# Waiting for the low half at a Down tile's fifth matmul, a new order of the last step's tiles, and low parts of the last group in other places

## The edit

- `down`: the four matmuls on the high half of a hidden tile wait for that half alone, and the two on the low half wait for the low half.
- Last step: TensorE puts the Down tiles of the step before one place later (none after the first half's `m1`), and all four of its own tiles follow all its products, in the order 0, 2, 1, 3, so that the accumulators of chunk 0 are complete after two of them. The last tile finishes accumulator 0 first. VectorE makes the low halves in that order, and `take` of the last group waits for each accumulator by itself.
- Last group: on GpSimd the low parts of B11 (from VectorE), B21, B22, T1 and T4 and the difference T3 move among the weight parts of the step before, and ScalarE makes the high parts of B22 and T1 earlier.

```diff
             def weights(n):
                 combine(n)
+                if n == FIRST[3]:
+                    for i in (B11, B21):
+                        low_t(3, i)
                 low_a1(n, 0)
                 low_a22(n)
                 low_a1(n, 1)
+                if n == FIRST[3]:
+                    pool.wait_ge(*x_ready(3, 1, 1))
+                    nc.gpsimd.tensor_tensor(t_f(T3 - T1), x_block(1, 1, 1), x_block(1, 0, 1), ALU.subtract
+                                            ).then_inc(t_ok[T3], 1)
                 if n:
                     low_dn(n - 1)
                 low_s(n, 0)
+                if n == FIRST[3]:
+                    for i in (B22, T1):
+                        low_t(3, i)
                 if n:
                     low_s(n, 1)
+                if n == FIRST[3]:
+                    low_t(3, T4)
...
             for n in range(NSB):
-                if n == FIRST[3]:
-                    low_t(3, T4)
-                    low_t(3, B22)
                 if n + 1 < NSB:
                     weights(n + 1)
-                if n == FIRST[3] - 1:
-                    pool.wait_ge(*x_ready(3, 1, 1))
-                    nc.gpsimd.tensor_tensor(t_f(T3 - T1), x_block(1, 1, 1), x_block(1, 0, 1), ALU.subtract
-                                            ).then_inc(t_ok[T3], 1)
                 if n == NSB - 1:
                     low_dn(n)
-                if n == FIRST[3] - 1:
-                    low_t(3, B21)
-                    low_t(3, T1)
...   (ScalarE, step n)
                 nonlinear(n, 1)
                 if n + 1 < NSB:
                     high_a1(n + 1, 1)
+                if n == FIRST[3] - 1:
+                    high_t(3, B22)
                 nonlinear(n, 2)
...
                 if n + 1 < NSB:
                     seed(2 * n + 2)
+                if n == FIRST[3] - 1:
+                    high_t(3, T1)
                 high_h(n, 1)
...
                 if n == FIRST[3] - 1:
-                    for i in (T3, T1, T4, B22):
+                    for i in (T3, T4):
                         high_t(3, i)
...   (TensorE)
-                pe.wait_ge(hlo_ok, 4 * n + i + 1)
-                for m in range(KD):
+                def high_part(m):
                     for w in (dn_lo, dn_hi):
                         nc.tensor.matmul(acc[2 * m + c][:, :], w[:, n % 2, u, m * P:(m + 1) * P], h_hi[:, t, :],
                                          start=first and w is dn_lo, stop=False, skip_group_check=True)
-                for m in range(KD):
-                    mm = nc.tensor.matmul(acc[2 * m + c][:, :], dn_hi[:, n % 2, u, m * P:(m + 1) * P], h_lo[:, t, :],
-                                          start=False, stop=(n == LAST[group] and i >= 2), skip_group_check=True)
-                mm.then_inc(down_mm, 1)
+                def low_part(m):
+                    if m == 0:
+                        pe.wait_ge(hlo_ok, 4 * n + (LOW_TURN_LAST[i] if n == NSB - 1 else i) + 1)
+                    return nc.tensor.matmul(acc[2 * m + c][:, :], dn_hi[:, n % 2, u, m * P:(m + 1) * P],
+                                            h_lo[:, t, :], start=False, stop=(n == LAST[group] and i >= 2),
+                                            skip_group_check=True)
+                pe.wait_ge(hhi_ok, 4 * n + i + 1)
+                high_part(0)
+                if n == NSB - 1 and i == 3:
+                    low_part(0).then_inc(last_m0, 1)
+                    high_part(1)
+                else:
+                    high_part(1)
+                    low_part(0)
+                low_part(1).then_inc(down_mm, 1)
...
-                    down(n - 1, 2 * a + 1)
+                    down(n - 1, 2 if n == NSB - 1 and a == 1 else 2 * a + 1)
                     m7(j)
                     m5(j)
                     if j + 1 < 2 * NSB:
                         m1(j + 1)
-                    if a == 0:
+                    if n == NSB - 1:
+                        if a == 1:
+                            down(n - 1, 3)
+                    elif a == 0:
                         down(n - 1, 2)
                     else:
                         down(n, 0)
                     m4(j)
                     m3(j)
-            for i in range(1, 4):
+            for i in LAST_ORDER:                 # (0, 2, 1, 3)
                 down(NSB - 1, i)
...   (VectorE)
-                dve.wait_ge(down_mm, 4 * LAST[group] + 3 + c)
+                if group < 3:
+                    dve.wait_ge(down_mm, 4 * LAST[group] + 3 + c)
+                elif c == 0:
+                    dve.wait_ge(down_mm, 4 * LAST[group] + 2)
                 for m in range(KD):
+                    if group == 3 and c == 1:
+                        dve.wait_ge(down_mm if m else last_m0, 4 * (LAST[group] + 1) if m else 1)
...
-                    low_t(3, B11)                # step FIRST[3] - 1
...
-                low_h(n, 1)
+                if n < NSB - 1:
+                    low_h(n, 1)
...
             add_c12(2 * NSB - 1)
+            low_h(NSB - 1, 2)
             gate(NSB - 1, 3)
-            low_h(NSB - 1, 2)
+            low_h(NSB - 1, 1)
             low_h(NSB - 1, 3)
```

More of the change, by code:

```diff
@@ L32 @@
 TILE_CHUNK = (0, 0, 1, 1)
+LAST_ORDER = (0, 2, 1, 3)
+LOW_TURN_LAST = (0, 2, 1, 3)
 def cond_residual_stack(nc, x, cond, w_base, b_base, lora_a, lora_b, l1_w, l1_mask, l1_bias,
@@ L191, in cond_residual_stack @@
         out_ok = [sem(f"out_ok{n}") for n in range(2)]
+        last_m0 = sem("last_m0")
         stored = sem("stored")
```

## What the kernel has to compute

```python
x = x + _L0_cond_ref(...)                  # base weights and LoRA, mixed by cond
x = x + _L1_cond_ref(...)                  # masked weights, summed with cond
x = x + sum_e w_e * down_e(gelu(gate_e(x)) * up_e(x))      # L2: shared + top 2 of 8
...
up   = einsum('bsd,bhd->bsh', x, w_up[argmax]) + b_up      # L3
gate = einsum('bsd,bhd->bsh', x, w_gate[argmax]) + b_gate
x = x + einsum('bsh,bdh->bsd', silu(up) * gate, w_down[argmax]) + b_down
```

## Baseline

| what | value |
|---|---|
| time, median of 3 | 471.43 us (471.41 to 471.56) |
| the profiled execution: time, span | 471.27 us, 469.3 us |
| TensorE matmul busy | 456.0 us, 97% of the span |
| VectorE, ScalarE, GpSimd busy | 78%, 70%, 66% |
| granted TensorE clock, mean | 0.998 |

### One profiled run, no edit

How to read it: one execution, slowest core, us unless ns; L and a number is a source line. 1 busy time by engine, 2 the same in 40 slices (tenths; PEclk the granted TensorE clock), 3 DMA queues, 4 the chain that set the end, 5 groups by cost and what they waited for, 6 DMA issues and landing times.

```text
span 469.3 us, 6355 instructions
## 1 busy us (share of the span) xinstructions
PE 456.0 (97%) x2032; PEld 374.3 (80%) x2032; DVE 367.1 (78%) x464; ACT 328.8 (70%) x622; POOL 309.2 (66%) x305
## 2 busy tenths in 40 slices
PE   7889999999999999999999999999999999998995
PEld 6677888888888888888888888888888888785874
DVE  5997576888877676668868888777768787899876
ACT  6558566777777666776668777776667767887652
POOL 4768567667776677566676677666675676769710
PEclk9999999999999999999999999999999999999999
DMA  8910040165400754004031040220400000000043
GB/s 259 383 54 1 0 135 1 40 160 72 135 1 6 191 74 135 0 1 136 1 91 44 1 134 1 69 67 1 134 0 1 1 1 1 1 1 0 0 78 103
DMA packets 58976, 29.52 MB, mean 63 GB/s; under 512 B 40384, under 2 KB 53312, under 8 KB 58944
## 3 DMA queue, kind: packets, MB, share of 16 engines
q1 hardware_dynamic: 56320, 28.47, 21.9%
q10 hardware_dynamic: 2624, 0.66, 0.6%
HBM read 27.02 MB, written 2.10 MB: 62 GB/s over the span
## 4 chain that ended last, share of the span: by engine, by line
PE 86%; DVE 8%; issue 3%; DMA 1%; POOL 1%; ACT 0%; SPq 0%; DVEq 0%; POOLq 0%
PE bank L864 21%; PE bank L811 18%; PE bank L805 18%; PE bank L807 18%; PE bank L867 10%; PE bank L760 1%; DVE g_f L1099 1%; DMA l_nat<-in_L_cond_weight_dram 1%; DVE bank L963 1%; DVE h_lo L1106 1%; DVE t_lo L1057 1%; POOL t_lo L451 1%; DVE t_lo L1017 1%; PE bank L877 0%; DVE x_f L1034 0%
## 5 line engine op out<-in xcount | busy, mean ns | idle before, releaser
L811 PE MATMUL bank<-t_lo,gu_hi 128*128 128x512 f32 x392 | 152.9, 390 | 0.6 <-POOL t_lo L451 0.6
L805 PE MATMUL bank<-t_hi,gu_hi 128*128 128x512 f32 x392 | 153.0, 390 | 0.0
L807 PE MATMUL bank<-t_hi,gu_lo 128*128 128x512 f32 x392 | 152.5, 389 | 0.0
L1106 DVE TENSOR_TENSOR h_lo<-g_f,h_hi 128x512 fp32r<-128x512 f32 x112 | 113.5, 1014 | 36.5 <-ACT h_hi L602 36.4
L602 ACT ACTIVATE h_hi<-g_f 128x512 fp32r<-128x512 f32 x112 | 70.2, 630 | 44.6 <-DVE g_f L1094 33.8
L441 POOL TENSOR_TENSOR gu_lo<-s_f,gu_hi 128x512 fp32r<-128x512 f32 x56 | 75.0, 1340 | 23.2 <-ACT gu_hi L557 23.2
L864 PE MATMUL bank<-h_hi,dn_lo 128*128 128x512 f32 x224 | 87.8, 392 | 2.4 <-DVE h_lo L1106 2.4
L864 PE MATMUL bank<-h_hi,dn_hi 128*128 128x512 f32 x224 | 87.2, 389 | 0.0
L811 PEld LDWEIGHTS bank<-t_lo,gu_hi 128*128 128x128 f32 x392 | 73.6, 188 | 17.1 <-POOL t_lo L451 1.5
L805 PEld LDWEIGHTS bank<-t_hi,gu_hi 128*128 128x128 f32 x392 | 73.6, 188 | 15.9 <-DVE m_lo L1027 0.5
L807 PEld LDWEIGHTS bank<-t_hi,gu_lo 128*128 128x128 f32 x392 | 73.6, 188 | 15.1
(11 more groups left out here) (117 smaller groups left out, 603.5 us busy)
## 6 DMA issues: line engine op xcount, KB each, us to landing
raw_gu<-n_L_cond_skill_gate_dram SPq DMA_DIRECT2D x8, 512.0 KB, 4.2
raw_gu<-in_L_cond_skill_up_dram SPq DMA_DIRECT2D x8, 512.0 KB, 5.6
raw_dn<-n_L_cond_skill_down_dram SPq DMA_DIRECT2D x8, 512.0 KB, 6.4
l_nat<-in_L_cond_weight_dram SPq DMA_DIRECT2D x8, 256.0 KB, 4.6
x_nat<-in_x_dram SPq DMA_DIRECT2D x4, 512.0 KB, 6.1
raw_dn<-_L_cond_shared_down_dram SPq DMA_DIRECT2D x4, 512.0 KB, 6.7
raw_gu<-_L_cond_shared_gate_dram SPq DMA_DIRECT2D x3, 512.0 KB, 4.2
raw_gu<-in_L_cond_shared_up_dram SPq DMA_DIRECT2D x3, 512.0 KB, 5.1
```

What stands on the lines that cost most here:

```text
L805: nc.tensor.matmul(bank[:, :], gu_hi[:, n % 2, a, w, :], t_hi[b][:, t, :], start=start, stop=False, skip_group_check=True)
L807: nc.tensor.matmul(bank[:, :], gu_lo[:, n % 2, a, w, :], t_hi[b][:, t, :], start=False, stop=False, skip_group_check=True)
L811: nc.tensor.matmul(bank[:, :], gu_hi[:, n % 2, a, w, :], t_lo[b][:, t, :], start=False, stop=True, skip_group_check=True).then_inc(made, 1)
L1106: nc.vector.tensor_tensor(h_lo[:, t, :], g_f[:, t, :], h_hi[:, t, :].bitcast(F32), ALU.subtract).then_inc(hlo_ok, 1)
```

## Expected

TensorE was taken to bound the kernel, so only its idle time could be won: 1.0 + 0.8 + 1.7 + 0.7 = 4.2 us, less 0.3 us, giving 471.4 - 3.9 = 467.5 us, range 466.4 to 469.2.

## Timing with the edit

Change in run time: -0.59%.

The changed kernel took 468.61 us (median of 8 runs, 467.88 to 470.1), beside 471.43 us for the kernel before in the same comparison. The ratio is 0.9941 with a 95% interval of 0.9929 to 0.9954: 0.6% or 2.8 us faster. The runs of the changed kernel spread over 2.2 us, so differences of a few tenths are read from the traces here (one execution of each kernel) and not from the times.

What follows compares the result with a forecast made beforehand.

Steps and rivals of the forecast that it cites:

- The split wait, 1.0 us at the start of the last group: Start of the last group: with the low half needed only at the fifth matmul, four matmuls run in the longest wait; 1.0 us.
- The moved low parts, 0.8 us more in the same stretch: Start of the last group: waits on GpSimd's low part and smaller gaps mostly go, as GpSimd works a step earlier; 0.8 us.
- The idle time of the last step, 1.7 us: Last step: with four Down tiles after the products, the activation chain hides behind the first, ready one; 1.7 us won.
- The final additions, 0.7 us: End of the last step: only one final addition, instead of two, follows the last matmul; 0.7 us won.
- The 0.3 us taken off for copies that must keep up with one tile less: Last step: one less tile between the first products, where copies must now keep up; 0.3 us deducted from the gain.

## Afterwards

### Why the prediction was right, and which of its steps failed

**The cause of the gain.** The kernel became 2.8 us faster because TensorE, which issues a matmul every 0.23 us and bounds the kernel, lost its waits on the low halves of hidden tiles: 0.89 us at the start of the last group (from the product at 420.95 us to the first product after the next three Down tiles), 1.66 us from there to the transposes, most of it in the last step, and 0.31 us before the last group. The split wait (a Down tile's first four matmuls wait for the high half alone) and the new order of the last step's tiles make it: with these two alone, and the low parts of the last group in their old places, the kernel's ratio to the kernel before was 0.9941, the same as with the whole change; with the split wait alone undone 1.8 of the 2.9 us that the trace shows from 46 us on were lost. The prediction (467.5 us, 3.9 us won) had the direction and the main cause, and the measured 468.61 us lies in its range; it was 1.1 us too hopeful, in two of its four terms.

**The split wait, 1.0 us at the start of the last group: right in its mechanism, and in its size partly by balance.** The prediction held that four matmuls run during the longest wait for a low half. With the split wait and without the moved low parts, the stretch there went from 13.25 to 12.37 us, 0.88 us. In the changed kernel the tile that had begun at 432.72, after a gap of 1.28 us, begins right behind the product ahead of it. But the 0.88 us are a net: ahead of three Down tiles gaps of 2.2 us went (0.4, 0.4 and 1.4 with the slow matmul behind each), and about 1.4 us came back as other waits, most of them for VectorE's work. The prediction counted the longest of the three gaps here and nothing of what came back.

**What it did not count: 0.31 us before the last group.** From TensorE's 201st matmul to the product at 420.95 us every kernel with the split wait took 374.23 us, the kernel before 374.53.

**The moved low parts, 0.8 us more in the same stretch: this step failed.** It held that the waits on GpSimd's low parts go once GpSimd makes them a step earlier. They did go, but the stretch takes 12.36 us with the moves and 12.37 without. VectorE and GpSimd together are the limit in this stretch: from 421 to 434 us VectorE was busy for 12.8 of 13 us before and after, GpSimd for 12.6 before and 12.9 after, and each slows the other. Against the kernel with the low parts in their old places, the moves took away a gap of 0.35 us (for the low part of B21) and one of 0.36 us (for a hidden tile's low half), and made the gaps for VectorE's low parts of T2 and T3 longer (B21, T2 and T3 are among the seven t tiles), from 0.46 to 0.65 us and from 0.09 to 0.55 us: what GpSimd gave earlier, VectorE gave later. VectorE began T2's low part at 424.57 in place of 424.07, since its work ahead of it ran beside the moved GpSimd work (the combination T4 took 1.23 us, 0.77 before), and the subtraction itself took 1.78 us beside a GpSimd one of 1.75 us. When GpSimd was made to wait for it, it took 0.68 us and the stretch shrank by 0.43 us; the next stretch grew by as much. The Trainium skill has a rule for this in "SBUF — State Buffer", section "Who interferes with whom": GpSimd and VectorE share a pair of ports, and the sharing is an exclusive lock. The trace agrees, in that the two take turns: GpSimd's subtraction ended at 425.80 (424.05 + 1.75), VectorE's at 426.35, GpSimd's next at 427.49 and VectorE's next at 428.05, so that VectorE's ended 0.55 us after GpSimd's each time (alone it takes 0.68) and GpSimd's 1.14 us after VectorE's (alone 1.30). A VectorE addition with one input in PSUM took its usual 0.68 us beside a GpSimd subtraction.

**What the moves do win.** Without them a gap of 0.4 us opened in the step after, 0.42 us over the whole stretch: GpSimd came late to the last step's weight combinations, ScalarE waited 1.06 us for them, and TensorE for ScalarE's next copy. The kernel before had no such gap, because its TensorE was 0.9 us slower to get there. So the moves do not bring time themselves; they keep GpSimd ahead of a TensorE that the split wait made faster. In the times of the runs this 0.4 us could not be told from nothing.

**The idle time of the last step, 1.7 us: right.** The prediction wanted the activation chain of the last tiles hidden behind four tiles that follow the products. The stretch up to the transposes lost 1.66 us, close to the sum of the gaps that were there (0.93 and 0.48 us, and 0.11 us behind each). It takes both parts: with the old order of the last step and the split wait 0.90 us were won, since the low half of one tile still came 0.5 us late for its fifth matmul; with the new order and waits for the low half ahead of the tile, 0.98 us.

**The final additions, 0.7 us: this step failed too.** It held that the kernel ends sooner with one addition fewer behind the last matmul, and that copies, transposes and the store follow as before. The last addition did end 0.66 us earlier relative to the first transpose (0.95 in place of 1.61 us behind it). Of that 0.41 us reached the last copy: with the additions out of the way, the 16 transposes take 1.91 us in place of 2.32. And of the 0.41 us only 0.09 reached the end, because the last four stores are the limit there. The first of them is issued 1.48 us after the first transpose in both kernels (464.58 - 463.10, 462.02 - 460.54), and from its first packet on the data of all four, 1.05 MB, take 2.99 us before and 2.91 us with the change (351 and 360 GB/s), with the 16 DMA engines busy for 90% or more of most of that time. So the last copy, being earlier, only waits longer for its store: 3.44 us from the last copy to the end, in all four kernels with the new order 3.44 to 3.45, and 3.11 us in the two without.

**The 0.3 us taken off for copies that must keep up with one tile less: not needed.** TensorE shows no gap above 0.02 us between 431 us and the transposes in the changed kernel.

The terms as measured from the product at 420.95 us on: 0.88 for the split wait, about 0 for the moves at that place, 1.66 in the last step, 0.09 at the end: 2.64 us in the trace. With the 0.31 us ahead of it the change wins 2.9 us; the first 46 us, in which no edit acts, took 0.30 us longer in the changed kernel's trace, and the medians of the times differ by 2.8 us.

### What to carry to other kernels

When a low-order part of an operand comes late, wait for it at the first instruction that reads it: four matmuls of 0.23 us then run in that wait, and the stretch in which the longest waits lay became 0.88 us shorter here by that alone. Before work is moved into the pauses of one engine, look at what its neighbour does in the same microseconds: where VectorE is busy for 12.8 of 13 us and GpSimd for 12.6, what GpSimd does earlier VectorE does later, and the move won 0.01 us there of 0.8 expected. A faster bottleneck needs its suppliers earlier: an engine that was just in time before (GpSimd here) makes a new gap of 0.4 us once TensorE is 0.9 us ahead. And a gain counts only as far as the next limit: 0.41 us at the last copy were 0.09 us at the end, because the stores were already running.

### What the runs showed of the hardware

- A TensorE that waited pays once more behind the wait: the matmul after the one that waited comes about 0.34 us later and not 0.23, 0.11 us at the longest waits of the kernel before (432.72, then 433.06; 458.24, then 458.58).
- GpSimd's 128x512 subtraction is slowed too, from 1.30 us (at 424.77, GpSimd held back) to 1.75 us (at 424.05 in the changed kernel), in stretches where VectorE's takes 1.78 in place of 0.68 us.
- The first 46 us, in which no edit acts, differed by 0.55 us between traces (46.17 to 46.72). What makes this difference was not looked into; it is as large as the differences that the experiments were to tell apart, and only the cuts in the trace separate them. Behind it a stretch without a difference in the program repeats closely: 374.23 us, to 0.01, in all four kernels with the split wait.
